# A GNN and expert-FFN layer: Gate's first loads reordered, routing of tokens rewritten, gate and expert stages in one block

### What is the reference?

```python
def _rgcn(x, edge_index, edge_type, weight, root, bias):
    src, dst = (edge_index[0], edge_index[1])
    msgs = x[src]
    out = x @ root + bias
    for r in range(weight.shape[0]):
        mask = (edge_type == r).astype(x.dtype)
        sums = jax.ops.segment_sum(msgs * mask[:, None], dst, num_segments=n)
        cnt = jax.ops.segment_sum(mask, dst, num_segments=n)
        out = out + (sums / jnp.maximum(cnt, 1.0)[:, None]) @ weight[r]
    return out

# GNN layer, on layernorm(x); x = x + h
u = _rgcn(x, edge_index, edge_type, weight, root, bias)
z = jnp.concatenate([u, x], axis=1) @ w_gate + b_gate
h = jnp.tanh(u) * z + x * (1.0 - z)

# expert layer, on layernorm(x); x = x + out
scores = jax.nn.softmax(x @ gate_w.T, axis=-1)
top_scores, sel = jax.lax.top_k(scores, 2)
sel_flat = sel.T.reshape(-1)
order = jnp.argsort(sel_flat, stable=True)
tok_sorted = order % N
x_sorted = x[tok_sorted]              # tokens grouped by expert
h = jax.nn.silu(ragged_dot(x_sorted, w1, gs)) * ragged_dot(x_sorted, w3, gs)
y = ragged_dot(h, w2, gs)
out = jnp.zeros((N, D), x.dtype).at[tok_sorted].add(y * scores_sorted[:, None])
```

### What was edited?

In Gate, the first z rows go to a buffer of their own (`zg_first`), their banks are seeded ahead of the last accumulation, and the loads of u, the bias row, the weight chunks and x are issued in another order. The top two experts of a token are found from logits less the mean's part, without the exponential and the row's scale, since neither changes the order; the scores come from the exponentials later. A token's position is counted in its lane over the tiles before (scans on VectorE), and across lanes by two small matmuls; the first seven tiles are ranked during tile 8 of Gate, two more while the last tile's gate product runs, and the last tile at the end. One-hots and placed values are bf16: the token index as lane and tile, the score in three parts. The two blocks become one: the first expert's weights are loaded during the last tile of Gate, ScalarE writes their high parts (before, VectorE did), and TensorE places the scores ahead of the first hidden tile, whose products are reordered. The diff is cut to its core.

```diff
+        zg_first = nc.alloc_sbuf_tensor_at("zg_first", [P, KC, NP], F32, offset=OFF_T + 4 * KC * NP)
+        assert gath_at[5] == OFF_YOUT + 4 * KB and gath_at[0] == zb.at
+        u = [nc.alloc_sbuf_tensor_at("u0", [P, D], F32, offset=gath_at[5]), zb.put("u1", [P, D], F32)]
...
-        EARLY, PC = NT - 2, 5
...
-        def choose(v, step, a, b):
-            step(v.tensor_reduce(red[:, 1, a:b], pr[:, a:b], AX.X, ALU.add))
-            step(v.reciprocal(red[:, 2, a:b], red[:, 1, a:b]))
-            step(v.tensor_tensor(pr[:, a:b], pr[:, a:b], red[:, 2, a:b].unsqueeze(2).to_broadcast([P, b - a, X]), ALU.mult))
+        EARLY, LATE, MAGIC = NT - 3, NT - 1, 1.5 * 2.0 ** 30
+        def logits_at(j):
+            return psum[7][:, 0:X] if j == LATE else LOGITS[:, j * X:(j + 1) * X]
+        def top_two(v, step, a, b):
             for j in range(a, b):
-                ins = v.max(top[:, j, :], pr[:, j, :])
+                ins = v.max(lgx[:, j, X:2 * X], lgx[:, j, 0:X])
...
+            return v.tensor_tensor(oh_e[:, 2 * a:2 * b, :],
+                                   sel_f[:, a:b].rearrange("p j s -> p (j s)").unsqueeze(2).to_broadcast([P, 2 * (b - a), X]),
+                                   iota[:, 0:X].unsqueeze(1).to_broadcast([P, 2 * (b - a), X]), ALU.is_equal)
+        def both_slots(v, a, b):
+            pairs = oh_e[:, 2 * a:2 * b, :].rearrange("p (j s) e -> p j s e", s=2)
+            return v.tensor_tensor(taken[:, a:b], pairs[:, :, 0], pairs[:, :, 1], ALU.add)
+        def place_in_lane(v, step, a, b):
+            pairs = oh_e[:, 2 * a:2 * b, :].rearrange("p (j s) e -> p j s e", s=2)
+            step(v.tensor_tensor(wit[:, 2 * a:2 * b, :].rearrange("p (j s) e -> p j s e", s=2), pairs,
+                                 before_tile[:, a:b].unsqueeze(2).to_broadcast([P, b - a, 2, X]), ALU.mult))
+            return v.tensor_reduce(pos_in[:, 2 * a:2 * b], wit[:, 2 * a:2 * b, :], AX.X, ALU.add)
+        def less_largest(v, step, a, b):
+            step(v.tensor_tensor(ex[:, a:b], lgx[:, a:b], lgx[:, a:b, X:X + 1].to_broadcast([P, b - a, 2 * X]),
+                                 ALU.subtract))
+            return v.tensor_tensor(ex[:, a:b], ex[:, a:b],
+                                   rstd2[:, a:b].unsqueeze(2).to_broadcast([P, b - a, 2 * X]), ALU.mult)
...
+                def fetch_first_z():
+                    sp.wait_ge(y_ready3, 3 * NT + 1)
+                    sp.wait_ge(y_out3[0], 16 * (3 * NT // 2 + 1))
+                    sp.dma_start(zg_first[:, :, 0:P],
+                                 YX[1, 0:P, :].rearrange("p (k n) -> p k n", n=P)).then_inc(g_in4[0], 16)
...
+                        if g == 3 and j == 4:
+                            fetch_first_z()
                         if g == 3 and j == NT - 2:
                             for i in range(2):
                                 sp.wait_ge(y_out3[i], 16 * NT)
-                            sp.wait_ge(g_used, ET - (ET - GR) % GR)
+                            sp.wait_ge(g_used, last_use(4))
+                            sp.dma_start(bgate_b[:], b_gate.partition_broadcast(P)).then_inc(rows_in, 16)
+                            sp.wait_ge(g_used, last_use(5))
                             fetch_u(0)
                         if g == 3 and j == NT - 1:
-                            sp.wait_ge(g_used, ET - (ET - 1) % GR)
-                            sp.dma_start(bgate_b[:], b_gate.partition_broadcast(P)).then_inc(rows_in, 16)
-                            sp.wait_ge(g_used, ET - (ET - 2) % GR)
+                            sp.wait_ge(g_used, last_use(0))
+                            fetch_u(1)
+                            sp.wait_ge(g_used, last_use(1))
                             sp.dma_start(gw_rows[0:X, :], gate_w).then_inc(small_in, 16)
                             sp.wait_ge(y_ready3, 4 * NT)
-                            load4(2)
-                            load4(3)
+                            for n in (2, 3, 4, 5):
+                                load4(n)
...
-                for n in (4, 5):
+                for n in (6, 7):
                     load4(n)
+                fetch_x(0)
+                sp.wait_ge(y_out3[1], 16 * (3 * NT // 2 + 1))
+                fetch_z(1)
+                fetch_x(1)
...
+                    if d == NT - 2:
+                        sp.wait_ge(seeded, NT)
+                        sp.wait_ge(th_done, NT)
+                        sp.wait_ge(tu_done, 2 * NT)
+                        sp.wait_ge(gwt_done, 1)
+                        sp.wait_ge(once, GATE_W_SUMS)
+                        load_w13(0)
+                load_w2(0)
...
+                def high_w13(c):
+                    at = slice(4 * c, 4 * c + 4)
+                    act.wait_ge(raw13_in, 32)
+                    act.wait_ge(z_done, 2 * NT)
+                    a.activation(w13hi[:, 0, at], raw13[:, at], ACT.Copy).then_inc(w13_hi, 1)
+                xt_part(LATE, (0,))
+                xt_part(LATE, (1,))
+                high_w13(0)
+                x_norm2(LATE)
+                act.wait_ge(rt_hot, 1)
+                a.activation(place_tok[:, :, 0], tile_hot[:], ACT.Copy, scale=lane_row[:, 0:1]).then_inc(rt_hot, 1)
+                high_w13(1)
+                act.wait_ge(raw2_in, 16)
+                a.activation(w2hi[:, 0], raw2[:], ACT.Copy).then_inc(w2_hi, 1)
                 act.wait_ge(rt_lg, 1)
-                nc.scalar.activation(pr[:, 0:EARLY], lg[:, 0:EARLY], ACT.Exp).then_inc(rt_exp, 1)
-                xt_part(NT - 1)
-                x_norm2(NT - 1)
+                a.activation(ex[:], ex[:], ACT.Exp).then_inc(rt_exp, 1)
...
+                def seed(j):
+                    i = j % 2
+                    if j == 0:
+                        dve.wait_ge(rows_in, 16)
+                        dve.wait_ge(acc_done, ET // GROUP - 1)
+                    if j >= 2:
+                        dve.wait_ge(x1_done, j - 1)
+                    dve.wait_ge(g_in4[i], 16 * (j // 2 + 1))
+                    of_x = zg[:, i].rearrange("p (k n) -> p k n", n=P) if j else zg_first[:, :, 0:P]
+                    v.tensor_tensor(banks[:, (2 + 2 * i) * BANK:(4 + 2 * i) * BANK].rearrange("p (k n) -> p k n", n=P),
+                                    of_x, bgate_b[:].rearrange("p (k n) -> p k n", n=P), ALU.add).then_inc(seeded, 1)
+                assert (ET // GROUP - 1) % 3
                 for n in range((ET - HR) // GROUP, ET // GROUP):
+                    if n == ET // GROUP - 1:
+                        seed(0)
...
                 make_u(0)
+                split_lo4(0)
+                u_low(0)
+                split_lo4(1)
                 v.tensor_scalar(rstd_1[:], rstd[:], 1.0, None, ALU.add)
                 v.scalar_tensor_tensor(shift1[:], mean[:], -1.0, rstd[:], ALU.mult, ALU.mult).then_inc(once, 1)
-                split_lo4(0)
-                split_lo4(1)
-                u_low(0)
-                seed(0)
                 split_lo4(2)
                 split_lo4(3)
...
+                def choose_early():
+                    n = EARLY
+                    step1(v.tensor_tensor(lg_add[:, 0:n], gw_neg[:].unsqueeze(1).to_broadcast([P, n, X]),
+                                          mv2[:, 0:n, 0].unsqueeze(2).to_broadcast([P, n, X]), ALU.mult))
+                    dve.wait_ge(lg_done, n)
+                    v.tensor_tensor(lgx[:, 0:n, 0:X], LOGITS[:, 0:n * X].rearrange("p (j e) -> p j e", e=X),
+                                    lg_add[:, 0:n], ALU.add).then_inc(once, 1)
+                    dve.wait_ge(once, LOGITS_READ)
+                    step1(top_two(v, step1, 0, n))
+                    step1(both_slots(v, 0, n))
+                    for e in range(X):
+                        ins = v.tensor_tensor_scan(before_tile[:, 1:n + 1, e], ones_e[:, 0:n], taken[:, 0:n, e], 0.0,
+                                                   ALU.mult, ALU.add)
+                    step1(ins)
+                    step1(place_in_lane(v, step1, 0, n))
+                    step1(less_largest(v, step1, 0, n))
+                def choose_late():
+                    step1(v.tensor_tensor(lg_add[:, EARLY:LATE], gw_neg[:].unsqueeze(1).to_broadcast([P, LATE - EARLY, X]),
+                                          mv2[:, EARLY:LATE, 0].unsqueeze(2).to_broadcast([P, LATE - EARLY, X]), ALU.mult))
+                    dve.wait_ge(lg_done, LATE)
+                    step1(v.tensor_tensor(lgx[:, EARLY:LATE, 0:X],
+                                          LOGITS[:, EARLY * X:LATE * X].rearrange("p (j e) -> p j e", e=X),
+                                          lg_add[:, EARLY:LATE], ALU.add))
+                    step1(top_two(v, step1, EARLY, LATE))
+                    step1(both_slots(v, EARLY, LATE))
+                    step1(v.tensor_tensor(before_tile[:, EARLY + 1], before_tile[:, EARLY], taken[:, EARLY], ALU.add))
+                    v.tensor_tensor(before_last[:], before_tile[:, EARLY + 1], taken[:, EARLY + 1],
```

(203 more changed lines are left out.)

615 lines of the change are left out of this document (264 added, 351 removed).

### Where does the old version spend its time?

One profiled execution on the slowest core, in us unless ns is written; L12 is line 12 of the kernel. 1 busy time (PEld: TensorE's weight loads), 2 busy tenths in 40 slices (PEclk: granted clock), 3 DMA queues, 4 the chain that ended last, 5 costly groups with the idle time before them and its releaser, 6 DMA issues. The chain is left out here.

```text
span 1738.4 us, 21736 instructions
## 1 busy us (share of the span) xinstructions
PE 1659.6 (95%) x7670; PEld 1359.9 (78%) x7670; DVE 1031.1 (59%) x1512; ACT 649.9 (37%) x935; POOL 776.2 (45%) x674
## 2 busy tenths in 40 slices
PE   7999999999999999999999999999799968999997
PEld 5888888888888888888777878878578857777886
DVE  8574655566333342424599999999867676334300
ACT  2311111132222213121366666656554413444553
POOL 1002434586655656565556665655200004545543
PEclk9999999999999999999999999999899978999999
DMA  6229999624444353434789888888844437786654
GB/s 215 91 83 339 309 311 290 205 67 137 144 123 157 109 164 110 151 128 130 280 303 316 282 297 294 285 310 280 284 159 175 143 130 230 194 227 164 180 108 61
DMA packets 181752, 346.26 MB, mean 199 GB/s; under 512 B 25602, under 2 KB 82994, under 8 KB 181648
## 3 DMA queue, kind: packets, MB, share of 16 engines
q1 hardware_dynamic: 91648, 176.38, 30.0%
q0 software_dynamic: 46336, 126.51, 24.9%
q10 hardware_dynamic: 43664, 41.99, 7.5%
HBM read 243.69 MB, written 101.12 MB: 198 GB/s over the span
## 5 line engine op out<-in xcount | busy, mean ns | idle before, releaser
L1517 POOL DMA_INDIRECT gathered<-Y,edges x184 | 233.2, 1267 | 165.3 <-PE banks L1672 136.1
L1482 POOL DMA_INDIRECT SORTED<-edges,place_at x167 | 200.9, 1203 | 186.1 <-DMA SORTED<-edges,place_at 141.9
L878 ACT ACTIVATE ghi<-gathered,edge_w 128x1024 fp32r<-128x1024 f32 x184 | 210.9, 1151 | 138.4 <-DMA gathered<-Y,edges 83.8
L1273 DVE SCALAR_TENSOR_TENSOR glo<-gathered,edge_w,ghi 128x1024 fp32r<-128x1024 f32 x184 | 235.1, 1278 | 25.6 <-ACT ghi L878 25.5
L1493 POOL DMA_INDIRECT edge_w<-INV,edges x184 | 179.6, 976 | 127.1 <-DMA edge_w<-INV,edges 102.0
L1534 PE MATMUL banks<-whi,xhi 128*128 128x512 f32 x480 | 190.6, 397 | 0.6 <-DVE xlo L1112 0.6
L1536 PE MATMUL banks<-whi,xlo 128*128 128x512 f32 x480 | 187.3, 390 | 0.0
L1535 PE MATMUL banks<-wlo,xhi 128*128 128x512 f32 x480 | 187.1, 390 | 0.0
L823 ACT ACTIVATE ring_hi<-raw_chunk 128x512 fp32r<-128x512 f32 x140 | 83.2, 625 | 256.4 <-PE banks L1634 184.0
L1671 PE MATMUL banks<-ghi,sel 128*128 128x512 f32 x368 | 145.1, 394 | 12.6 <-DVE glo L1273 12.5
L1630 PE MATMUL banks<-ring_hi,xhi 128*128 128x512 f32 x400 | 155.7, 389 | 0.0
(11 more groups left out here) (342 smaller groups left out, 3482.3 us busy)
## 6 DMA issues: line engine op xcount, KB each, us to landing
raw<-in_L_ffn_w SPq DMA_DIRECT2D x24, 1024.0 KB, 9.7
t_set<-in_L_gnn_weight ACTq DMA_DIRECT2D x80, 256.0 KB, 6.2
TW<-t_set ACTq DMA_DIRECT2D x80, 256.0 KB, 4.4
raw_chunk<-TW SPq DMA_DIRECT2D x80, 256.0 KB, 2.8
Y<-y_out SPq DMA_DIRECT2D x60, 256.0 KB, 4.2
raw_chunk<-in_L_gnn_weight SPq DMA_DIRECT2D x60, 256.0 KB, 3.0
Y<-half_v SPq DMA_DIRECT2D x50, 256.0 KB, 2.4
w_stage<-in_L_gnn_weight SPq DMA_DIRECT2D x22, 512.0 KB, 5.7
```

What stands on the lines that cost most here:

```text
L878: nc.scalar.activation(ghi[:, t % HR], gath[t % GR][:], ACT.Copy, scale=edge_w[:, t:t + 1]).then_inc(g_hi, 1)
L1273: v.scalar_tensor_tensor(glo[t % GR][:], gath[t % GR][:], edge_w[:, t:t + 1], ghi[:, t % HR].bitcast(F32), ALU.mult, ALU.subtract).then_in ...
L1482: nc.gpsimd.indirect_dma_start(out=SORTED, out_offset=bass.IndirectOffsetOnAxis(ap=place_at[:, c:c + 1], axis=0), in_=entry[:, c], in_offs ...
L1517: nc.gpsimd.indirect_dma_start(out=gath[t % GR][:], out_offset=None, in_=Y, in_offset=bass.IndirectOffsetOnAxis(ap=edges[:, t, 0:1], axis= ...
```

### How long did it take before?

| what | before |
|---|---|
| time, median of 3 runs (lowest to highest) | 1735.82 us (1735.78 to 1738.44) |
| time of the profiled execution | 1740.14 us |
| span of the profiled execution | 1738.4 us |
| granted TensorE clock, mean | 0.982 |
| busy share of the span: TensorE, VectorE, ScalarE, GpSimd | 95%, 59%, 37%, 45% |

### What was expected?

The prediction took TensorE to bound the kernel except in two gaps, at Gate's start and between Gate and experts. Gains of 5 + 7 = 12 us gave 1723.5 us, range 1716 to 1731 us.

### What happened to the run time?

Faster: a run takes 0.73% less time than it did.

| what | before | after |
|---|---|---|
| time, median on one chip | 1736.88 us | 1724.19 us (1723.13 to 1725.43) |
| ratio, 95% interval | | 0.9927 [0.9912, 0.9942] |
| time of the profiled execution | 1740.14 us | 1725.1 us |
| span of the profiled execution | 1738.4 us | 1723.0 us |

The kernel is 12.7 us faster by the medians. The two traced executions differ by 15.4 us in span: the one before lay 3.3 us above its median.

What follows compares the result with a forecast made beforehand.

Steps and rivals of the forecast that it cites:

- Gate's start: First gate matmul: z rows fetched and banks seeded earlier start it 6 us sooner; 1 us given back, so 5 us.
- The gap ahead of the experts: Between Gate and experts: gather 9 us earlier by boundary, chain and placing; 7 us of it counted.
- the boundary: Between Gate and experts: the block boundary keeps VectorE idle for 4.2 us; removing it gains 4 us.
- the chain to the first placing matmul: Ahead of the gather: no exponentials or integer casts in the chain, first nine tiles ranked earlier; about 3 us.
- the placing: Ahead of the gather: placing matmuls of 4.45 us put at half in bf16, a gain of 2 us.
- The step that missed: Before the first gated tile: scores placed earlier no longer fill the wait there; 7 of the gather's 9 us counted.
- a net of 7: Gap between Gate and experts: 7 us counted of the 9 us by which the gather comes earlier.
- The slower rival: Before the gather: late weight loads delay ScalarE's split, holding up gather and scores; near 1741 us, 0.05 to slower.

### Why the prediction came out right, and which step missed

The kernel got 12.7 us faster, from 1736.9 to 1724.2 us, where 12 us were forecast. **The cause is in two parts of about 6 us each: TensorE no longer waits for the seed of its banks at Gate's start, and the gather between Gate and experts comes earlier.** With Gate's old start put back alone, the kernel took 1730.5 us, 6.3 us more, and was still 5.9 us faster than before. That the sum fits so well is partly luck: a shorter first hidden tile and a longer expert stage, both put at nothing, nearly cancel.

- **Gate's start, 5 us forecast: right.** The first gate matmul waited 9.00 us for the seed and now waits 1.41 us for the split of u. It starts 7.4 instead of 13.2 us after the last edge matmul, and 6.3 us were measured at the end of the kernel.
- **The gap ahead of the experts, 9 us forecast at the gather: right in size and nearly in its pieces.** In the trace, the way from the last half of x1 to the chain of small operations fell from 7.6 to 2.6 us (5.0 saved, 4 forecast for the boundary; VectorE's idle time in it fell from 4.23 to 0.98 us, and the rest is row statistics that now run inside the chain), the chain to the first placing matmul from 11.0 to 7.5 us (3.4 saved, 3 forecast), the placing from 4.7 to 3.0 us (1.7 saved, 2 forecast). That makes 10.1 us. Moving the ranking of nine tiles back to the end of Gate cost 5.5 us. The boundary's waits put back, with ScalarE's split of the weights behind the exponentials, cost 3.4 us in the medians, not quite clear of the spread; the wait for the stored rows alone cost 0.7 us, which the spread doesn't resolve. No run puts back the placing in its old type alone, so its size is from the traces.
- **The step that missed: of the gain at the gather, 2 us were to come back before the first gated tile is turned, because scores placed earlier no longer fill the wait there; the rest of that way, and the expert stage behind it, were taken as unchanged.** The wait did appear: TensorE waits 1.59 us for GpSimd's product ahead of that tile, and for nothing before. But the way from the first turned row to it became shorter, 14.5 instead of 17.6 us, as TensorE's busy time in it fell from 17.55 to 12.93 us. Its granted clock there was 0.80 instead of 0.69, which by estimate is 2.6 us of it (0.31 of 17.6 us less 0.20 of 14.5 us); the matmuls of the scores, now in bf16, take 1.61 instead of 2.42 us; what the new order of the products does is not shown, as no run puts the old order back. On equal work the tile came 12.5 us earlier after Gate, more than the 10.1 us of the gather. What came back did so later: the expert stage grew from 268.5 to 272.8 us, and to 273.3 us in a second trace of the changed kernel. So forecast and time agree on a net of 7 against 5.9 us by a larger gain and a larger loss than were named, which is luck. The traces show more than the timed runs, since the traced execution of before was 3 us above its median.
- **What makes the stage longer.** VectorE splits an expert's weights just when GpSimd multiplies a tile's gate and hidden halves. GpSimd's products take 0.73 and 0.74 us in the median, but 2.57 and 1.58 us beside the split of the third expert's weights; TensorE waits 1.61 us, and the 10 us around that wait have a granted clock of 0.83. In all, its waits for these products make 7.6 instead of 5.8 us, and the lower clock costs 1.7 us against 1.0 in the kernel before; that is 2.5 of the 4.3 us. The rest is busy time of TensorE: 0.38 us are two small matmuls for the spare row that lay ahead of the stage before, and 1.4 us are unexplained. With the boundary's waits put back, the same stage took 269.6 us: its trace has no window under 1.00 and 1.9 us less of these waits than a trace of the changed kernel from the same chip, which is 3.6 of the 3.7 us between them. The Trainium skill, page "SBUF — State Buffer", section "Who interferes with whom", says that VectorE and GpSimd share one pair of SBUF ports, held for a whole instruction, and that a VectorE operation with two SBUF inputs contends with GpSimd's reads. The trace agrees: the product of 2.57 us ran beside VectorE's subtraction of two SBUF tensors and ended 0.6 us after it. The product of 1.58 us ran beside a cast, which has one input, and what delayed it is not settled here. With the search for a spare row moved into the first hidden tile, the stage took 269.9 us. But the collision had only moved: the first gated tile waited 2.6 us and came 1.5 us later after Gate, the low clock followed it there, and the time stayed at 1724.4 us. How much of the 4.3 us could be had back is open.
- **The slower rival didn't occur.** It had ScalarE's split of the first expert's weights hold up the last normalized rows and the exponential. ScalarE wrote the first high part at 1404.63 us, while VectorE still worked on the row statistics, waited 2.04 us for these, and normalized the rows at 1408.57 us. The scores were placed at 1422.73 us with no wait in the row, and the first hidden product started at 1424.13 us instead of 1443.73.

### What carries over to other kernels?

A wait of one engine for a small transfer at a stage's start can be worth most of its length if the data can be had earlier (here 9.00 us of wait became 1.41, and 6.3 us reached the end): look for which releaser ended last, here the seed and not the split. Time taken out of a gap should be followed past the gap: see which operations of other engines now fall together, and measure the next stage's length and clock too. Bookkeeping that needs only part of the data belongs under the matmuls that run anyway; at the end of Gate the same ranking cost 5.5 us.

### What did the hardware show beyond this?

- GpSimd's 128x256 product took 0.73 us in the median and up to 2.66 us beside VectorE's split; VectorE's own cast grew from 1.23 to 1.75 us and its subtraction from 2.29 to 2.69 us around the product of 2.57 us.
- TensorE was busy for all of the 10 us from 1456, and yet the next window, with the wait of 1.61 us, has a granted clock of 0.83. In the kernel whose VectorE waits for the stored rows, the 10 us with the same wait, there 1.87 us, kept a clock of 1.00, so the wait alone doesn't decide it.
- Twenty one-hot operations of VectorE, 128x128 in bf16, took 3.34 us, and TensorE's five matmuls on each group of five 0.39 to 0.41 us. With bf16 the placing is VectorE's, not TensorE's.
